# A graph attention kernel on one core: 20 of 25 dense tiles of each layer in pairs by seven half-size products

## The diff under test

Two tiles and a relation are treated as a 2 x 2 block product: the rows are the two tiles, the inner halves are feature chunks 0 to 2 and 3 to 5, the columns are the two halves of W's columns. Seven products of three matmuls each take the place of eight. They are called by their left side: A11, A12 and A22 (halves of x) and S1 to S4 (sums of such halves, made by VectorE in `sum_x`, four for a pair). The right sides are quarters of W or sums of these (`sum_w`, three for each relation; a fourth in place of a quarter, `sum_w_in_place`, when the plain tiles no longer need it). A12 accumulates on A11's bank, S3 and A22 on S2's, S4 on S1's. ScalarE copies A11 and A11 + A12; VectorE adds the other five to what was copied (`add_product`). `ORDER` interleaves the 210 products of a layer so that what builds on another follows some products later. The first five tiles stay plain.

With it: the look-up groups are spread over the turns of seven products (24 of three lists in layer 0 for 16, 18 of six lists in layer 1 for 16), layer 0's look-up takes up to three relations in one matmul, the lists are loaded group by group (`load_places` on ScalarE's queue) and not at once; the row-end turns of layer 0 come in the third tile and not in the fourth; the exponentials go head by head among the last products, with two of the four turns of weights; SP loads two tiles at a time (`load_pair`); zeroing is cut anew, with three parts of VectorE and three of GpSimd behind the last products; and the sums of W lie where seven of nine early tiles of x lay, so that `EARLY` is 2. The cut diff:

```diff
+    PLACE = {"A11": -1, "S2": 0, "S1": 1, "A12": 4, "S3": 5, "S4": 9, "A22": 10}
+    LEFTS = len(PLACE)
+    ORDER = [(left, u) for _, left, u in sorted((LEFTS * u + at, left, u) for u in range(TIMES) for left, at in PLACE.items())]
+    TURN = R * LEFTS
+    BY_ACT = ("A11", "A12")
-    GROUPS = [2 * len(n) for n in LOOKED]
-    BURST = [18, 16]
+    GROUPS = [24, 18]
+    BURST = 16
     LEAD = [8, 1]
+    PACE = [5.0, 5.5]
+    K_SPOTS = [[168, 171, 174, 186], [150, 152, 180, 183]]
...
-        return LEAD[l] + UNITS * n // BURST[l] if n and n % BURST[l] == 0 else 0
+        units = LEAD[l] + PACE[l] * (n // BURST)
+        return int(units) if units <= PLAIN else PLAIN + int(2 * (units - PLAIN))
...
+        def out_bank(left, u):
+            return 3 * (u % 2) + (0 if left in BY_ACT else 2 if left in ("S1", "S4") else 1)
-        spare = [(max(RL * R * HM + RL * R, looking_room(1)[-1]), ALPHA_AT), (ALPHA_AT + RL, AMAX_AT),
-                 (AMAX_AT + RL, K_AT), (K_AT + STEPS, K_AT + STEPS * HM)]
-        early = [big[0:TN, at:at + D] for a, b in spare for at in range(a, b - D + 1, D)]
+        early = [big[0:TN, at:at + D] for at in range(SUMS_END[1], ALPHA_AT - D + 1, D)]
...
+                def product(left, u):
+                    pair, r = divmod(u, R)
+                    b = out_bank(left, u)
+                    if left == "A11":
+                        pe.wait_ge(s["x_summed"], PAIRS * l + pair + 1)
...
+                    elif left == "A12":
+                        pe.wait_ge(s["dense_out"], act_out("A11", u))
+                    elif left == "S4":
+                        pe.wait_ge(s["halves_out"], dve_out(l, "S1", u))
+                    elif left == "S3":
+                        pe.wait_ge(s["halves_out"], dve_out(l, "S2", u))
+                    else:
+                        pe.wait_ge(s["halves_out"], dve_out(l, "S3", u))
+                    for c in range(DC // 2):
+                        last = pe.matmul(bank[b][0:TN, 0:HALF], left_side(left, pair)[:, c, :], right_side(l, left, r)[:, c, :],
+                                         start=(left in ("A11", "S1", "S2") and c == 0), stop=(c == DC // 2 - 1),
+                                         skip_group_check=True)
+                    last.then_inc(s["dense_done"], 1)
+                for j, (left, u) in enumerate(ORDER):
+                    product(left, u)
+                    g, m = divmod(j, LEFTS)
+                    if g < GROUPS[l] and 1 <= m <= PER[l]:
+                        look_up(g, m - 1)
+                    if j in K_SPOTS[l]:
+                        turn_k(K_SPOTS[l].index(j))
...
+                def sum_x(pair):
+                    a11, a12, a21, a22, s1, s2, s3, s4 = (x_pair(pair % 2, i) for i in range(8))
+                    dve.wait_ge(s["pair_loaded"][pair % 2], 32 * (PAIRS // 2 * l + pair // 2 + 1))
+                    link(nc.vector.tensor_tensor(s1, a21, a22, ALU.add))
+                    link(nc.vector.tensor_tensor(s2, s1, a11, ALU.subtract))
+                    link(nc.vector.tensor_tensor(s3, a11, a21, ALU.subtract))
+                    nc.vector.tensor_tensor(s4, a12, s2, ALU.subtract).then_inc(s["x_summed"], 1)
+                def add_product(left, u):
...
+                    dve.wait_ge(s["dense_done"], product_done(left, u))
+                    nc.vector.tensor_tensor(out_, in_, acc, ALU.add).then_inc(s["halves_out"], 1)
...
+                for r in range(R):
+                    sum_w(r)
+                place_hot(0)
+                dve.wait_ge(s["dense_done"], 2 * UNITS + UNITS * 3)
+                sum_x(0)
+                for r in range(R):
+                    sum_w_in_place(r)
+                for j, (left, u) in enumerate(ORDER):
+                    if left not in BY_ACT:
+                        add_product(left, u)
+                    if j % TURN == TURN // 2 + 2 and j // TURN + 1 < PAIRS:
+                        sum_x(j // TURN + 1)
+                    g, m = divmod(j, LEFTS)
+                    if g + 1 < GROUPS[l] and m == 3:
+                        place_hot(g + 1)
+                    if l == 0 and g < GROUPS[0] and 4 <= m < 4 + PER[0]:
+                        select(g, m - 4)
...
-                    nc.gpsimd.memset(big[0:TN, 0:ALPHA_AT], 0.0).then_inc(s["sums_zeroed"], 1)
+                    nc.gpsimd.memset(big[0:TN, 0:SUMS_AT[0]], 0.0).then_inc(s["sums_zeroed"], 1)
+                    nc.gpsimd.memset(big[0:TN, SUMS_END[0]:ALPHA_AT], 0.0).then_inc(s["sums_zeroed"], 1)
...
+                    for a, b in ((ALPHA_AT, AMAX_AT), (AMAX_AT, K_AT), (MASKS_AT, ACCW)):
+                        nc.vector.memset(big[0:TN, a:b], 0.0).then_inc(s["sums_zeroed"], 1)
```

More of the change, by code:

```diff
@@ new lines, in rgat_kernel, with x_pair, left_side @@
+        XW = DC * TN
+        def x_pair(slot, i, n=1):
+            at = WORK[0] + slot * 4 * XW + i * (XW // 2)
+            return work[:, at:at + n * (XW // 2)]
+        LEFT = {"A11": 0, "A12": 1, "A21": 2, "A22": 3, "S1": 4, "S2": 5, "S3": 6, "S4": 7}
+        def left_side(left, pair):
+            return x_pair(pair % 2, LEFT[left]).rearrange("p (c n) -> p c n", c=DC // 2)
+        def out_bank(left, u):
+            return 3 * (u % 2) + (0 if left in BY_ACT else 2 if left in ("S1", "S4") else 1)
@@ L304, in flat_qk, with staged, in_bank @@
             return ring[0:2 * R * HEADS[l], 6, k % 2 * P:k % 2 * P + TN]
+        def staged(l, slot, half):
+            if HEADS[l] > 1:
+                return heads(ring[0:TN, slot, 0:ROWW[l]], HEADS[l])[:, half * (HALF // PIECE):(half + 1) * (HALF // PIECE), 0:PIECE]
+            return ring[0:TN, slot, half * HALF:(half + 1) * HALF]
+        def in_bank(l, left, u):
+            acc = bank[out_bank(left, u)][0:TN, 0:HALF]
+            return heads(acc, HALF // PIECE) if HEADS[l] > 1 else acc
         def found_places(m):
@@ L739, in dense, with look_up @@
                             between[u]()
-                def dense_pair(i, between=()):
-                    for k in range(2):
-                        pe.wait_ge(s["drow_loaded"][k], 16 * (l * PAIRS + i + 1))
-                        dense(U + 2 * i + k, k, {u: between[2 * i + k, u] for u in range(UNITS)
-                                                 if between and (2 * i + k, u) in between})
                 place_hots = looking_room(l)[1]
-                def look_up(i, k, m):
-                    g = 2 * (i - LOOKED[l][0]) + k
+                def look_up(g, m):
+                    k = g % 2
                     if m == 0:
@@ L848, in _ @@
+                for h in range(len(E_SPOTS[l]), H):
+                    turn_e(h)
+                pe.wait_ge(s["dense_out"], DENSE_OUT)
+                pe.wait_ge(s["halves_out"], HALVES_OUT * (l + 1))
                 pe.wait_ge(s["w_ready"], HM + 1 + l)
@@ L1014, in _, with exponentials @@
                 act.sem_inc(s["dense_done"], 2 * UNITS)
[L1016 to L1020 removed]
+                def exponentials(h):
+                    act.wait_ge(s["diff_ready"], HM * l + h + 1)
+                    nc.scalar.activation(amax[:, h, :], alpha[:, h, :], ACT.Exp).then_inc(s["e_ready"], 1)
@@ L1049, in _ @@
-                with act.Fori(middle, NT // 2) as i:
-                    for k in range(2):
-                        take_dense(2 * i + k, i, k)
-                take_dense(NT - 1, NT // 2, 0, {5 if H > 1 else 1: exponentials})
+                        b = u % FIRST_BANKS if n == 0 else u
+                        i_ = bank[b][0:TN, 0:n_cols]
+                        nc.scalar.copy(staged(l, slot, first // HALF), heads(i_, n_cols // PIECE) if H > 1 else i_
+                                       ).then_inc(s["dense_out"], 1)
```

444 lines of the change are left out of this document (265 added, 179 removed).

## The program it belongs to

```python
def rgat_conv(x, W, q, k, b, src, dst, etype, heads, out_ch, n_nodes):
    xr = jnp.einsum('nd,rdf->rnf', x, W)          # the dense product
    oi = xr[etype, dst]
    oj = xr[etype, src]
    alpha = jax.nn.leaky_relu(oi @ q + oj @ k, NEG_SLOPE)
    e = jnp.exp(alpha - segment_max(alpha, dst)[dst])
    a = e / (segment_sum(e, dst)[dst] + EPS)
    msg = (a[:, :, None] * oj.reshape(-1, heads, out_ch)).reshape(-1, heads * out_ch)
    return segment_sum(msg, dst) + b
h = elu(rgat_conv(x, W1, q1, k1, b1, ...))
x = layernorm(x + rgat_conv(h, W2, q2, k2, b2, ...))
```

## Where the time went without the edit

| | us |
|---|---|
| median of three runs | 2609.78 |
| lowest, highest | 2607.88, 2611.76 |
| the profiled execution | 2607.23 |
| its span, first to last instruction | 2605.6 |
| layer 0: dense stage, step loop | 122 to 739, 750 to 1330 |
| layer 1: dense stage, step loop | 1405 to 2009, 2018 to 2596 |

### One profiled run, no edit

The page is one execution under the profiler, slowest core; times in us unless marked ns, Lnnn a source line. Parts: engine busy times, 40 slices in busy tenths (PEclk is TensorE's granted clock), DMA queues, the critical chain, the costliest instruction groups (busy, mean ns, idle before and its releaser), DMA issues.

```text
span 2605.6 us, 43955 instructions
## 1 busy us (share of the span) xinstructions
PE 2541.4 (98%) x10745; PEld 1761.2 (68%) x10745; DVE 1096.0 (42%) x2152; ACT 1114.7 (43%) x3103; POOL 1638.7 (63%) x1705
## 2 busy tenths in 40 slices
PE   7999999999989999999989999999998999999998
PEld 3755666666669999999976556666654555555554
DVE  7634122222479888888894101011002232223332
ACT  1111111111159999999974111111111566666664
POOL 1277776676647777777735665665630777777775
PEclk9999999999999999999999999999999999999999
DMA  9542322323259999989843332222222999999996
GB/s 310 159 122 49 110 74 79 84 73 85 71 181 334 314 322 309 323 309 323 298 151 98 88 120 66 59 65 65 60 65 71 327 320 327 330 339 337 334 340 241
DMA packets 159747, 503.68 MB, mean 193 GB/s; under 512 B 56211, under 2 KB 56508, under 8 KB 159167
## 3 DMA queue, kind: packets, MB, share of 16 engines
q0 software_dynamic: 96816, 354.47, 40.9%
q1 hardware_dynamic: 54449, 143.18, 17.0%
q10 hardware_dynamic: 8396, 4.93, 0.7%
HBM read 422.86 MB, written 79.53 MB: 193 GB/s over the span
## 4 chain that ended last, share of the span: by engine, by line
PE 95%; DMA 2%; DVE 1%; issue 1%; POOL 0%; ACT 0%; DVEq 0%; ACTq 0%; SPq 0%; POOLq 0%
PE banks L734 44%; PE banks L864 22%; PE banks L888 11%; PE banks L884 11%; PE banks L565 3%; PE banks L762 1%; DMA big<-in_W_turned 1%; PE banks L756 1%; DMA ring<-xr_table,row_idx 1%; PE banks L558 1%; PE banks L628 1%; PE banks L576 1%; DVE ring L1324 0%; DMA qkw<-in_L_gnn_k 0%; DVE big L1618 0%
## 5 line engine op out<-in xcount | busy, mean ns | idle before, releaser
L734 PE MATMUL banks<-work 128*125 128x384 f32 x3600 | 1192.2, 487 | 0.0
L734 PEld LDWEIGHTS banks<-work 128*125 128x125 f32 x3600 | 663.1, 188 | 442.4 <-issue 1.2
L1259 POOL DMA_INDIRECT big<-k_table,row_idx x736 | 712.2, 968 | 348.1 <-issue 212.7
L1282 POOL DMA_INDIRECT ring<-xr_table,row_idx x704 | 670.3, 952 | 292.1 <-PE banks L864 96.8
L1033 ACT COPY ring<-banks 125x384 f32<-125x384 f32 x300 | 143.9, 480 | 1074.2 <-PE banks L734 1069.6
L1064 ACT ACTIVATE work<-work,wE 128x125 f32<-128x125 f32 x1760 | 553.3, 388 | 31.3 <-DVE work L1641 17.0
L864 PE MATMUL banks<-ring,work 128*125 128x193 f32 x2816 | 470.7, 327 | 5.4 <-ACT work L1064 5.4
L864 PEld LDWEIGHTS banks<-ring,work 128*125 128x125 f32 x2816 | 464.4, 187 | 5.7 <-issue 5.7
L1656 DVE TENSOR_TENSOR big<-big,banks 125x772 f32 x440 | 421.5, 958 | 66.9 <-PE banks L864 60.0
L1085 ACT ACTIVATE work<-rel,wE 128x125 f32<-128x125 f32 x440 | 216.3, 492 | 235.4 <-PE banks L888 226.1
L884 PE MATMUL banks<-ring,work 128*125 128x384 f32 x704 | 287.5, 490 | 11.5 <-DMA ring<-xr_table,row_idx 11.5
(11 more groups left out here) (252 smaller groups left out, 1392.9 us busy)
## 6 DMA issues: line engine op xcount, KB each, us to landing
xr_table<-ring SPq DMA_DIRECT2D x75, 337.8 KB
xr_table<-ring SPq DMA_DIRECT2D x75, 336.9 KB
work<-in_L_gnn_W SPq DMA_DIRECT2D x36, 384.0 KB, 6.3
big<-k_table,row_idx POOLq DMA_INDIRECT x736, 2.4
ring<-xr_table,row_idx POOLq DMA_INDIRECT x704, 5.1
work<-in_x_turned SPq DMA_DIRECT2D x25, 375.0 KB, 4.3
out<-work SPq DMA_DIRECT2D x25, 336.0 KB
big<-in_x_turned SPq DMA_DIRECT2D x20, 375.0 KB, 5.4
```

The lines of the kernel that those rows point to most:

```text
L734: last = pe.matmul(bank[b][0:TN, 0:n_cols], xT_slot(k, TN)[:, c, :], w_cols(r, first, n_cols)[:, c, :], start=(c == 0), stop=(c == DC - 1))
L1259: nc.gpsimd.indirect_dma_start(k_at(l, st), None, ktab[l], bass.IndirectOffsetOnAxis(ap=row_idx[:, st:st + 1], axis=0)).then_inc(s["k_gath ...
L1282: nc.gpsimd.indirect_dma_start(row_slot(l, st % GS), None, xrtab[l], bass.IndirectOffsetOnAxis(ap=row_idx[:, st:st + 1], axis=0)).then_inc ...
```

## On the chip

The edit saved 4.0% of the run time.

The changed kernel takes 2504.73 us (median of four runs, 2500.95 to 2506.69) against 2608.83 for the kernel before in the same session: a ratio of 0.9603, 95% interval 0.9592 to 0.9615. The forecast of 2509 was 4 us high, the mechanism is the forecast one, and one term of its sum was far too large. That the median came so near is in part chance: the profiled execution is the fastest of the four and lies 6 us under its forecast. The profiled execution took 2500.95 us, with a span of 2499.3 against 2605.6.

The account below looks back on a forecast made before the run. TensorE, busy for 98% of the span, was taken as the bound. Layer 0's -44.9 and layer 1's -55.3 us took the profiled 2607.2 to 2507.0; with 2.6 for the median, 2509 us was forecast, range 2497 to 2535.

Parts of the forecast that it names:

- Removed matmuls: Pairs of both layers: 90 fewer matmuls a layer at 0.645 us each, -58.1 us twice.
- Look-ups: TensorE's key look-ups: a group of three lists takes 1.58 us; +6.7 us in layer 0, +2.6 in layer 1.
- Row-end turn: Start of layer 0's dense stage: the turn moves from unit 21 to 16, so TensorE waits 1.6 us.
- Start of the pairs: Layer 0: first pair's sums ready at 238.0 us, plain tiles end at 241.4, so hidden with 3.4 us to spare.
- VectorE in the pairs at nothing: Pairs: VectorE's load, 10.4 of 15.1 us a turn in layer 0, about 6.5 of 14.6 in layer 1, costs nothing.
- Last key turn of layer 0: End of layer 0's products: TensorE waits for GpSimd's key gathers, 1 to 13 us, taken as 5.
- 46% of 74 us: Upper bound of layer 0's key wait: GpSimd loses 46% of the time of new sums and W2's 34 us.
- End of layer 0: Gap before layer 0's step loop: store and gather (8.7 us) remain, clearings slow first gathers; -1.0 us, bounds -2.7 and +3.
- Hand-offs: Rival: in layer 0's pairs VectorE's sums of x make look-ups late, up to 2.3 us a pair, +23 (2532); chance 0.14.
- Residual loads: Rival: seven more x tiles loaded in layer 1's step loop cost 8 us (2517); chance 0.09.
- Adds that hold GpSimd: Rival: VectorE's 150 adds slow layer 0's gathers, 38 us more at the last key turn (2547); chance 0.08.
- The clock: Rival: short TensorE waits for VectorE in the pairs lower its clock, 216 us over 60 turns (about 2725); chance 0.05.

Follow-up runs that it names:

- the run with eight products: The changed kernel with product A11's three matmuls run twice in each group of seven, 90 more matmuls a layer: 2619.26 us.
- the run with the long sums: The changed kernel with 36 more VectorE additions of 1760 columns a layer, both operands in SBUF, into a spare tile: 2542.30 us.

## Looking back

### Why the prediction was right, and where it was wrong

**Removed matmuls** (-58.1 twice): right to a microsecond. The stages give it (layer 1, from the first plain tile to the steps: 2017.5 - 1404.8 = 612.7 us before, 1910.0 - 1353.1 = 556.9 after, -55.8 against a forecast of -55.3), and the run with eight products gives it back.

**Look-ups** (1.58 us a group): 1.56. **Row-end turn** (1.6): 2.0. **Start of the pairs.** I worked out 238.0 us for the first sums of x and 241.4 for the plain tiles; the timelines have 237.08 + 0.55 = 237.63 and, in the chain above, 241.29. TensorE's timeline at the row-end turn, then VectorE's at the last sum of the first pair:

```profile
186.50 0.26 PE L868 MATMUL banks<-ident,small 110*12 110x110 f32 x1 [1.96 <-DVE small L1591]
186.59 4.05 PE L839 MATMUL banks<-work 128*125 128x384 f32 x12
```
```profile
237.08 0.55 DVE L1718 TENSOR_TENSOR work<-work 128x375 f32<-128x375 f32 x1
```

**VectorE in the pairs at nothing**: right. Its 300 additions took 165.8 us, 553 ns each, so 83 us a layer (forecast 75 to 80), with none of them late. Its load in the groups with look-ups was forecast too high: it is busy for 181.5 us from 260 to 560, 61% and not 69%. The two runs with more additions show how much room there was: with 2.9 us more a group waiting has begun.

**Last key turn of layer 0** (5 us, bounds 1.1 to 13): the mis-sized term. It measured 0.7, with 0.3 at the first key turn 1.0, just under the lower bound. The step that failed is "46% of 74 us": I took the share lost beside one run of 2.29 us operations and applied it to operations of 0.55 to 1.36 us. The changed kernel has the lengths one after the other, an operation of 2.29 us, a sum of weights (1.36) and a sum of x (0.55). VectorE's timeline:

```profile
216.31 2.29 DVE L1613 TENSOR_TENSOR big<-big 110x2048 f32<-110x2048 f32 x1
...
225.62 1.36 DVE L1703 TENSOR_TENSOR big<-work,big 128x1152 f32<-128x1152 f32 x1
...
270.11 0.55 DVE L1716 TENSOR_TENSOR work<-work 128x375 f32<-128x375 f32 x1
```

and GpSimd's, the gather that begins during each:

```profile
217.40 2.02 POOL L1397 DMA_INDIRECT big<-k_table,row_idx  x1 [0.30 <-issue]
...
226.71 1.09 POOL L1397 DMA_INDIRECT big<-k_table,row_idx  x1 [0.30 <-issue]
...
270.40 1.08 POOL L1397 DMA_INDIRECT big<-k_table,row_idx  x1 [0.30 <-issue]
```

Each of the three ends 0.82 us behind the end of its operation, as in the run with the long sums. So the loss is no share of VectorE's time: it is what this end adds to the 0.94 us of a gather, 1.08 us in the first case and 0.15 and 0.14 in the others, and it depends on when the gather begins. In layer 0's pairs the mean gather is 960 ns against 944 for the median one, 307 x 0.016 = 5 us lost in place of some 25 by the rule (46% of 21 us of sums of x and 34 of W2's products). And the loss has a cover that I named without counting: GpSimd still waits 17.7 us at its gates there. The number came out near the lower bound for these two reasons.

The rule of the Trainium skill that I weighed (SBUF — State Buffer, "Who interferes with whom": a DMA issued by GpSimd was not seen to stall beside a tensor_tensor with two SBUF inputs) gave 1.1 us and 2505, near the measured 1.0 and 2504.7. As a statement it did not hold here: gathers of 1.82 and 2.40 us began beside such operations, and 36 of them cost layer 0 38 us. The other half of the rule that I quoted, that such an operation meets GpSimd where GpSimd reads SBUF, may be what shows here, as a gather reads its row numbers (`row_idx`) from SBUF; no run tells. The agreement of the time came from the cover and the short operations.

**End of layer 0** (-1.0, bounds -2.7 and +3): the gap went from 11.4 to 8.5 us, so -2.9, a little beyond the lower bound (from the last product's end to the first step it is 11.9 and 8.5, -3.5). The path that I named, 8.7 us of store and gather, is what is left; the step that failed is the price of the clearings beside the first gathers. In the earlier trace rows one gather took 2.71 us beside a MEMSET; after, with the same MEMSET running, one takes 0.95 (timeline of both engines):

```profile
696.49 1.76 DVE L1864 MEMSET big<- 125x2048 f32 x1 [0.37 <-issue]
696.87 0.95 POOL L1422 DMA_INDIRECT ring<-xr_table,row_idx  x1 [0.30 <-issue]
```

What held the one of before I did not find out.

**Together**: layer 0's step loop begins 51.9 us sooner (698.6 in place of 750.4) against -44.9; of the 7.0 between them 4.0 is the key turn, 1.9 the end and 0.4 an earlier begin of the dense stage, which no term has; the other 0.7 I can't place. Layer 1 has -55.8 against -55.3, the rest +1.4. The profiled execution came out 6 us lower than forecast and the median 3.8 above it (I took 2.6), so a part of the miss cancelled by luck.

**The rivals.** Hand-offs: not at this load, shown by the run with additions done twice. Residual loads: nothing, shown by the kernel before with fewer loads ahead. Adds that hold GpSimd: refuted, mean gather 974, 980 and 984 ns with 150, 300 and 600 additions a layer. The clock: the pairs cycle through six banks at 1.00, even with a hand-off of 0.94 us twice a group. The Trainium skill (TensorE: Matmul & The Clock Gate, "A second HAM failure mode: psum-queue depth-cycling") has a kernel whose clock swings because of the short idle times in such a cycle; no run here shows that case. What the runs show is that the clock falls behind some waits of 2 us and more and not behind others: behind the row-end turn's 1.96 us above twelve records take 4.05 us, the full speed.

### What to carry to other kernels

When work is taken from the bounding engine and given to one with spare time, price the removed work from one row and then look first at distances: a hand-off to the next product costs 0.94 us, four products later it costs nothing, and here that order alone was worth 95 of the 104 us. A loss found beside long operations must not be carried over to short ones as a share of time; look at what ends the loss, count how many of the other engine's instructions meet it, and first subtract the idle time which that engine has at its own gates. After such a change look for idle time on the third engine: moving look-ups back to GpSimd gave another 18 us, about 2 of them by a later row-end turn.

### What the runs showed of the hardware that I had not expected

- A VectorE addition of two SBUF operands holds a GpSimd gather that begins during it until some 0.82 us after its own end: beside all 72 additions of 1.99 us (gathers of 1.82 and 2.40 us in place of 0.94 in the rows above), and beside those of 2.29, 1.36 and 0.55 us. Lone ones of 1.99 us cost GpSimd 1.4 us each in layer 0 and 1.1 in layer 1, lone ones of 0.55 us 0.14; additions with a PSUM operand cost none (mean gather 974, 980 and 984 ns with 150, 300 and 600 of them a layer).
- 119 waits of TensorE of up to 1.4 us left the granted clock at 1.00. Waits of 2 to 3 us did either: one of 1.97 us made the next six records 3.58 us in place of 2.10, one of 1.96 (the changed kernel) and one of 2.78 us (additions four times) left the records behind them at full speed. One of 7.32 us made the next six 4.04.
- The lower clock need not cost time: in the run with additions done four times, where VectorE set the pace, a granted clock of 0.94 left the time at VectorE's own sum (+105.9 us, forecast 107).
